# Attention scores and values as plain float32 products in a four-block transformer kernel

## The chip, the cores and the metric

The kernel runs on one core of one Trainium2 chip. The metric is the device time of one execution in microseconds (us). TensorE is called PE in the rows (PEld is its weight load), VectorE DVE, ScalarE ACT, GpSimd POOL, and the queue that issues the transfers SP.

## The reference

`x` has 16 sequences of 128 tokens of width 256, and `ctx` has the same shape. Four residual blocks follow one another, all in float32:

```
x = x + tanh(g_xattn[0]) * wkv(w, u, layernorm(x), ctx)
x = x + tanh(g_ffn[0])   * (relu(layernorm(x) @ sign(up).T * up_scale) @ sign(down).T) * down_scale * output_scale
h = layernorm(x)
q, k_new, v_new = h @ wq.T, h @ wk.T, h @ wv.T
k, v = concat(ctx, k_new), concat(ctx, v_new)          # 256 keys for 128 queries
x = x + tanh(g_xattn[1]) * softmax(q @ k.T / sqrt(256)) @ v @ wo.T
x = x + tanh(g_ffn[1])   * (1 shared expert + the top 3 of 7 routed experts, each silu(x @ W1) * (x @ Wg) @ W2)
```

The change touches the third block only: the products `q @ k.T` (scores) and `softmax @ v` (values).

## The kernel before

**Groups and passages.** The 16 sequences are worked in 8 groups of G = 2, so N = 256 tokens. The program of each engine is a row of passages of 25 slots. Passage g computes the experts of group g, the sign network and the attention ("layer") of group g + 1, and the recurrence ("wkv") of group g + 2. Passages -2 and -1 have no experts and fill the pipeline, and there ScalarE and GpSimd also split all weights. Passage 0, a loop over passages 1 to 5, passage 6 (no wkv) and passage 7 (experts alone) follow. The tables `AT` (passages with experts) and `START_AT` (passages -2 and -1), lines 40 to 107, give the slot in which each step stands; within a slot the order is experts, wkv, layer, weight splits. Each engine works through its own list in this order and waits on semaphores, so a step that waits holds up all that stands behind it on its engine.

**Split operands.** TensorE is given operands of type float32r. A float32 value is held as a part `hi` (a ScalarE copy into a float32r tile, `split_hi`, L632) and a part `lo` (value minus `hi`, on VectorE in `split_lo`, L913, or on GpSimd), and a product is written as three matrix products, hi by hi, lo by hi and hi by lo, accumulated in one bank (`accumulate`, L401; the profile puts each under L406). Transposes (L397, L502, L563) are plain float32 against an identity.

**The attention step.** The projections q, k and v land in the banks side 2, 1 and 0. The query is split into `qh`, `ql` (L705, L1075), the new keys into `kh[:, 1]`, `kl[:, 1]` (L708, L1079), the new values into `vh[:, 1]`, `vl[:, 1]` (L711, L1082). The context half of keys and values is loaded into `ctxT_a` and `ctx_a` (L324) and split by ScalarE (`kc_hi` L715, `vc_hi` L719) and GpSimd (`kc_lo` L841, `vc_lo` L845). In the rows all of `qh` and `ql` go by the names hid_hi and hid_lo, whose tiles they share, and `pth`, `ptl` by xh and xl. The scores are 3 times 4 matmuls of 128x128 weights by 256 columns (L554), then come the row maximum (L1085), exp (L723), transposes of the weights (L563), their split `pth`, `ptl` (L729, L1094), and the values, again 3 times 4 matmuls (L572).

**The loads.** `next_ctx` (L329) lets SP wait for both GpSimd splits and load the next context; `next_wkv` (L335) waits for `x1_ready` and loads the next vT and xw. In the queue each `next_ctx` stands ahead of a `next_wkv`, and the first of them stands behind all loads of weights (L377 to L380).

**The normalisations** are on ScalarE (`normalise`, L635), with the reciprocal root on GpSimd (L788).

Of the kernel before, what the change touches and what calls it, by code (L numbers as in the profile page):

```python
# [24 lines left out]
F32R = mybir.dt.float32r  # L25
# [4 lines left out]
P = 128  # L30
# [26 lines left out]
    "hid_ready": (23, 2, 3, 4), "hid_hi_ready": (24, 2, 3, 5), "x2h_ready": 8, "qh_ready": 9, "kh_ready": 11,  # L57
    "vh_ready": 13, "kc_hi": 3, "vc_hi": 0, "exp_p_done": 13, "pth_ready": 13, "att_scaled": 16, "oh_ready": 16,
# [3 lines left out]
    "ql_ready": 10, "kl_ready": 11, "vl_ready": 15, "max_ready": 13, "negmax_ready": 13, "rowinv_ready": 14,  # L62
    "ptl_ready": 15, "ol_ready": 18, "x3_ready": 19, "stat3_done": 19, "mv3_done": 19, "norm3_done": 22,
    "xml_ready": 23,

    "hid_lo_ready": (24, 1, 3, 3), "var2_done": 5, "rstd2_done": 6, "kc_lo": 4, "vc_lo": 6, "var3_done": 21,
# [29 lines left out]
    "hid_ready": (24, 0, 0, 1), "hid_hi_ready": (24, 0, 0, 4), "x2h_ready": 7, "qh_ready": 10, "kh_ready": 10,  # L96
    "vh_ready": 12, "kc_hi": 0, "vc_hi": 6, "exp_p_done": 10, "pth_ready": 13, "att_scaled": 16, "oh_ready": 19,
# [3 lines left out]
    "ql_ready": 14, "kl_ready": 15, "vl_ready": 21, "max_ready": 17, "negmax_ready": 17, "rowinv_ready": 21,  # L101
    "ptl_ready": 21, "ol_ready": 21, "x3_ready": 22, "stat3_done": 22, "mv3_done": 22, "norm3_done": 21,
    "xml_ready": 24,

    "hid_lo_ready": (24, 0, 0, 1), "var2_done": 5, "rstd2_done": 6, "kc_lo": 3, "vc_lo": 8, "var3_done": 21,
# [10 lines left out]
def flamingo_kernel(nc, x, ctx_in, ctxT_in, g_xattn, g_ffn, w_in, w_cols, u_cols, upT_in, downT_in, up_cols,  # L116
# [15 lines left out]
    with ctx:  # L132
# [78 lines left out]
        pth = xh[:].rearrange("p k (b t) -> p k b t", b=G)  # L211
        ptl = xl[:].rearrange("p k (b t) -> p k b t", b=G)
# [57 lines left out]
        dn_done ffn_scaled x2_ready kc_hi kc_lo vc_hi vc_lo q_done k_done v_done qh_ready ql_ready kh_ready  # L270
        kl_ready vh_ready vl_ready score_done max_ready negmax_ready exp_p_done rowinv_ready ptr_done
        pth_ready ptl_ready pv_done att_scaled otr_done oh_ready ol_ready wo_done x3_ready
# [45 lines left out]
        def _(sp):  # L318
# [5 lines left out]
            def load_ctx(g):  # L324
                for c in range(C):
                    sp.dma_start(ctxT_a[:, c], ctxT_g[:, c, group(g), :]).then_inc(s["ld_ctxT"], 16)
                sp.dma_start(ctx_a[:], ctx_g[:, group(g), :]).then_inc(s["ld_ctx"], 16)
# [64 lines left out]
        def _(pe):  # L392
# [97 lines left out]
            def wkv_slot(g, slot, at):  # L490
# [5 lines left out]
                if slot == at["ytr_done"]:  # L496
                    pe.wait_ge(s["y_ready"], g + 1)
                    wait(pe, s["kh_ready"], g)
                    wait(pe, s["kl_ready"], g)
# [17 lines left out]
            def layer_slot(f, slot, at, beside_wkv):  # L517
# [29 lines left out]
                if slot == at["score_done"]:  # L547
                    for ready in (s["qh_ready"], s["ql_ready"], s["kh_ready"]):
                        pe.wait_ge(ready, f + 1)
                    for i, (query, keys) in enumerate(((qh, kh), (ql, kh), (qh, kl))):  # L550
                        if i == 2:
                            pe.wait_ge(s["kl_ready"], f + 1)
                            pe.wait_ge(s["kc_lo"], f + 1)
                        last = accumulate([(side[2][:, b * 2 * T:(b + 1) * 2 * T], query[:, c, b * P:(b + 1) * P],  # L554
                                            keys[:, :, c, b]) for b in range(G) for c in range(C)], i, 3)
                    last.then_inc(s["score_done"], 1)
# [9 lines left out]
                if slot == at["pv_done"]:  # L566
                    for ready in (s["pth_ready"], s["vh_ready"], s["vl_ready"], s["vc_lo"]):
                        pe.wait_ge(ready, f + 1)
                    for i, (weights, values) in enumerate(((pth, vh), (pth, vl), (ptl, vh))):
                        if i == 2:  # L570
                            pe.wait_ge(s["ptl_ready"], f + 1)
                        last = accumulate([(side[0][:, b * D:(b + 1) * D], weights[:, part, b], values[:, part, b])  # L572
                                           for b in range(G) for part in range(2)], i, 3)
# [35 lines left out]
        def _(act):  # L609
# [22 lines left out]
            def split_hi(dst, src, done, scale=1.0):  # L632
                nc.scalar.activation(dst, src, ACT.Copy, scale=scale).then_inc(done, 1)  # L633

# [31 lines left out]
            def wkv_slot(g, slot, at):  # L666
# [14 lines left out]
                if slot == at["x1h_ready"]:  # L681
                    act.wait_ge(s["ltr1_done"], g + 1)
                    wait(act, s["pv_done"], g)
# [6 lines left out]
            def layer_slot(f, slot, at):  # L690
# [12 lines left out]
                if slot == at["qh_ready"]:  # L703
                    act.wait_ge(s["q_done"], f + 1)
                    split_hi(flat(qh), side[2][:], s["qh_ready"], scale=float(D) ** -0.5)  # L705
                if slot == at["kh_ready"]:
# [513 lines left out]
```

## Time and profile before

| | before |
|---|---|
| time, median of 3 runs | 519.68 us (518.98 to 519.99) |
| time of the profiled execution | 519.55 us |
| its span (first to last instruction) | 517.7 us |
| outside the span | 1.85 us |
| TensorE busy | 453.4 us, 88%, 3680 matmuls |
| VectorE busy | 358.9 us, 69% |
| GpSimd busy | 262.4 us, 51% |
| ScalarE busy | 242.3 us, 47% |
| mean granted clock of TensorE | 0.97 |

Busy times are shares of the whole span and say nothing of which engine others wait for; the timeline of each engine gives start, duration, the instruction, and in square brackets the idle time just before it with the instruction that ended it. A matmul's duration is longer than the distance to the next one, since matmuls overlap; what a matmul costs in a full stream is the distance between starts.

### The profile page before, as it was taken

Reading aid. Unit: us, or ns where it says so; the run is one execution under the profiler, and the core shown is the slowest. Engines: PE = TensorE matmul, PEld = TensorE weight load, DVE = VectorE, ACT = ScalarE, POOL = GpSimd, SP = SyncE. Lnnn points to the kernel's source line nnn. Section 1 sums busy time; section 2 is a strip of 40 time slices with the busy share of each in tenths; the row PEclk is TensorE's granted clock in tenths of the full one; section 3 lists DMA queues with packets and bytes.
Section 4 is the critical chain, followed back from the end, with each engine's and each line's share of the span. In section 5 each row is a group of like instructions: output and inputs, shape, how many; then the busy total and the mean of one; then the engine's idle time right before and its main releaser. Section 6 shows DMA issues by size and latency. Waiting matters only on the chain.

```text
span 517.7 us, 10208 instructions
## 1 busy us (share of the span) xinstructions
PE 453.4 (88%) x3680; PEld 441.8 (85%) x3680; DVE 358.9 (69%) x790; ACT 242.3 (47%) x496; POOL 262.4 (51%) x321
## 2 busy tenths in 40 slices
PE   0056463999999999999999999999999999999996
PEld 0045352999999999999999999999999999999896
DVE  4773662499748977697769965997489765666654
ACT  2247554634464445734563456344654445343231
POOL 2469797555455624582457435553456234513132
PEclk9997696799999999999999999999999999999999
DMA  5435254001100110011000200011001000000000
GB/s 162 144 102 163 82 170 134 1 1 43 42 21 1 42 42 22 0 41 41 0 20 14 63 5 20 0 41 41 20 0 41 0 21 2 1 2 19 2 1 20
DMA packets 26760, 20.53 MB, mean 40 GB/s; under 512 B 2928, under 2 KB 26736, under 8 KB 26736
## 3 DMA queue, kind: packets, MB, share of 16 engines
q1 hardware_dynamic: 26736, 20.21, 13.3%
q8 instruction: 14, 0.23, 0.2%
q14 instruction: 10, 0.08, 0.0%
HBM read 18.11 MB, written 2.10 MB: 39 GB/s over the span
## 4 chain that ended last, share of the span: by engine, by line
PE 49%; POOL 21%; issue 19%; DVE 5%; ACT 3%; DMA 1%; SPq 1%; POOLq 0%; DVEq 0%; ACTq 0%
PE h L406 20%; PE side L406 15%; PE expert_out L406 11%; POOL gated_lo L798 5%; POOL moe_lo L852 4%; PE side L397 3%; POOL hid_lo L803 2%; POOL p_state L814 2%; POOL rstd_f L788 2%; POOL kl L841 1%; ACT xfn L638 1%; POOL rstd_f L790 1%; DMA gates_raw<-in_output_scale 1%; POOL rstd_w L788 1%; DVE q_state L1033 1%
## 5 line engine op out<-in xcount | busy, mean ns | idle before, releaser
L798 POOL TENSOR_TENSOR gated_lo<-work,gated_hi 128x512 fp32r<-128x512 f32 x64 | 82.8, 1294 | 97.6 <-ACT gated_hi L623 97.6
L406 PE MATMUL h<-xmh,moe_hi 128*128 128x256 f32 x512 | 84.7, 288 | 2.7 <-ACT cmp L627 2.0
L406 PE MATMUL h<-xmh,moe_lo 128*128 128x256 f32 x512 | 82.1, 282 | 0.0
L406 PE MATMUL h<-xml,moe_hi 128*128 128x256 f32 x512 | 82.0, 282 | 0.0
L406 PEld LDWEIGHTS h<-xmh,moe_hi 128*128 128x128 f32 x512 | 70.2, 191 | 4.4 <-issue 4.2
L406 PEld LDWEIGHTS h<-xml,moe_hi 128*128 128x128 f32 x512 | 70.3, 191 | 0.0
L406 PEld LDWEIGHTS h<-xmh,moe_lo 128*128 128x128 f32 x512 | 70.2, 190 | 0.0
L803 POOL TENSOR_TENSOR hid_lo<-hid,hid_hi 128x512 fp32r<-128x512 f32 x32 | 41.5, 1297 | 55.5 <-ACT hid_hi L633 55.3
L992 DVE SCALAR_TENSOR_TENSOR work<-expert_out,wgt,work 128x256 f32<-128x256 f32 x112 | 48.9, 478 | 15.6 <-PE expert_out L406 13.8
L997 DVE SCALAR_TENSOR_TENSOR work<-work,h 128x512 f32<-128x512 f32 x64 | 43.4, 678 | 14.0 <-ACT work L617 14.0
L617 ACT ACTIVATE work<-h 128x512 f32<-128x512 f32 x64 | 38.0, 594 | 31.4 <-PE h L406 31.3
L623 ACT ACTIVATE gated_hi<-work 128x512 fp32r<-128x512 f32 x64 | 40.0, 626 | 24.8 <-DVE work L1002 24.7
L1002 DVE TENSOR_TENSOR work<-work,h 128x512 f32<-128x512 f32 x64 | 44.0, 687 | 7.8 <-PE h L406 1.2
L406 PE MATMUL expert_out<-moe_hi,gated_hi 128*128 128x256 f32 x256 | 43.4, 291 | 1.7 <-DVE work L992 1.7
L638 ACT ACTIVATE xfn<-x,rstd_f 128x256 f32<-128x256 f32 x32 | 17.5, 594 | 57.3 <-POOL rstd_f L790 57.3
L406 PE MATMUL expert_out<-moe_lo,gated_hi 128*128 128x256 f32 x256 | 41.0, 282 | 0.0
L406 PE MATMUL expert_out<-moe_hi,gated_lo 128*128 128x256 f32 x256 | 41.0, 282 | 0.0
L406 PEld LDWEIGHTS expert_out<-moe_hi,gated_hi 128*128 128x128 f32 x256 | 34.6, 189 | 2.1 <-issue 2.1
L406 PEld LDWEIGHTS expert_out<-moe_hi,gated_lo 128*128 128x128 f32 x256 | 35.1, 188 | 0.0
L406 PEld LDWEIGHTS expert_out<-moe_lo,gated_hi 128*128 128x128 f32 x256 | 35.0, 189 | 0.0
L652 ACT ACTIVATE hid<-side,up_col 128x256 f32<-128x256 f32 x56 | 23.6, 477 | 14.7 <-PE side L406 14.7
L1033 DVE RECIPROCAL q_state<-q_state 128x128 f32<-128x128 f32 x32 | 29.0, 928 | 0.0
(191 smaller groups left out, 917.0 us busy)
## 6 DMA issues: line engine op xcount, KB each, us to landing
xw<-in_x SPq DMA_DIRECT2D x8, 256.0 KB, 2.9
vT<-in_ctxT_in SPq DMA_DIRECT2D x16, 128.0 KB, 2.4
ctxT_a<-in_ctxT_in SPq DMA_DIRECT2D x16, 128.0 KB, 2.4
ctx_a<-in_ctx_in SPq DMA_DIRECT2D x8, 256.0 KB, 3.0
more_raw<-in_W SPq DMA_DIRECT2D x8, 256.0 KB, 2.9
out<-work SPq DMA_DIRECT2D x8, 256.0 KB, 2.2
work<-in_W SPq DMA_DIRECT2D x6, 256.0 KB, 3.1
more_raw<-in_Wg SPq DMA_DIRECT2D x4, 256.0 KB, 2.8
```

The source lines that it names most:

```text
L406: last = nc.tensor.matmul(dst, a, b, start=(part == 0 and i == 0), stop=(part == parts - 1 and i == len(steps) - 1), skip_group_check=True)
L617: nc.scalar.activation(act_buf[:, e % 2], bank_h1[e % 2][:], ACT.Tanh, scale=0.5).then_inc(s["tanh_done"], 1)
L623: nc.scalar.activation(flat(gated_hi[:, e % 2]), act_buf[:, e % 2], ACT.Copy).then_inc(s["ghi_ready"], 1)
L638: last = nc.scalar.activation(dst[:, b], src[:, b], ACT.Identity, scale=rv[:, 1, b:b + 1], bias=rv[:, 2, b:b + 1])
L652: last = nc.scalar.activation(hid[:, p % 2, k * N:(k + 1) * N], hidden_bank(f, p)[:, k * N:(k + 1) * N], ACT.Relu, scale=up_col[:, 2 * p + ...
L798: nc.gpsimd.tensor_tensor(flat(gated_lo[:, e % 2]), act_buf[:, e % 2], flat(f32(gated_hi[:, e % 2])), ALU.subtract).then_inc(s["glo_ready" ...
L803: nc.gpsimd.tensor_tensor(flat(hid_lo[:, p % 2]), hid[:, p % 2], flat(f32(hid_hi[:, p % 2])), ALU.subtract).then_inc(s["hid_lo_ready"], 1)
L852: nc.gpsimd.tensor_tensor(lo, ring[n % RING], f32(hi), ALU.subtract).then_inc(s["split_lo_done"], 1)
L992: last = nc.vector.scalar_tensor_tensor(acc[:, b], bank_out[:, b * D:(b + 1) * D], wgt[:, b, e:e + 1], (x23 if e == 0 else acc)[:, b], ALU ...
L997: nc.vector.scalar_tensor_tensor(act_buf[:, e % 2], act_buf[:, e % 2], 1.0, bank_h1[e % 2][:], ALU.add, ALU.mult).then_inc(s["act_done"], 1)
L1002: nc.vector.tensor_tensor(act_buf[:, e % 2], act_buf[:, e % 2], bank_h2[e % 2][:], ALU.mult).then_inc(s["gated_ready"], 1)
L1033: nc.vector.reciprocal(part, part).then_inc(s["den_inv"], 1)
```

## The change

The products of scores and of values take their operands as plain float32, and each is one accumulation of 4 matmuls in place of 3 times 4. So the splits of query, keys, values and attention weights go: per group 4 subtractions on VectorE, 2 on GpSimd and 2 copies on ScalarE. Four further ScalarE copies keep their place and write plain float32 tiles. The context is loaded straight into `keys[:, 0]` and `values[:, 0]`, and its next load waits for `score_done` and `pv_done`. The attention weights no longer lie in `xh`, so `x1h_ready` waits for `v_done`. No slot of a remaining step changes. The normalisations are not touched.

```diff
-        qh, ql = hid_hi[:, 0], hid_lo[:, 0]
-        ctxT_a = sb("ctxT_a", [P, C, G, T])
-        ctx_a = sb("ctx_a", [P, G, D])
-        kh = sb("kh", [P, 2, C, G, T], F32R)
-        kl = sb("kl", [P, 2, C, G, T], F32R)
-        vh = sb("vh", [P, 2, G, D], F32R)
-        vl = sb("vl", [P, 2, G, D], F32R)
+        query = hid[:, 1].rearrange("p (c n) -> p c n", c=C)
+        keys = sb("keys", [P, 2, C, G, T])
+        values = sb("values", [P, 2, G, D])
+        prob_t = sb("prob_t", [P, 2, G, T])
...
             def next_ctx(f):
-                sp.wait_ge(s["kc_lo"], f + 1)
-                sp.wait_ge(s["vc_lo"], f + 1)
+                sp.wait_ge(s["score_done"], f + 1)
+                sp.wait_ge(s["pv_done"], f + 1)
                 load_ctx(f + 1)
...
                 if slot == at["score_done"]:
-                    for ready in (s["qh_ready"], s["ql_ready"], s["kh_ready"]):
+                    for ready in (s["q_ready"], s["k_ready"]):
                         pe.wait_ge(ready, f + 1)
-                    for i, (query, keys) in enumerate(((qh, kh), (ql, kh), (qh, kl))):
-                        if i == 2:
-                            pe.wait_ge(s["kl_ready"], f + 1)
-                            pe.wait_ge(s["kc_lo"], f + 1)
-                        last = accumulate([...], i, 3)
+                    pe.wait_ge(s["ld_ctxT"], 16 * C * (f + 1))
+                    last = accumulate([(side[2][:, b * 2 * T:(b + 1) * 2 * T], query[:, c, b * P:(b + 1) * P],
+                                        keys[:, :, c, b]) for b in range(G) for c in range(C)], 0, 1)
...
                 if slot == at["pv_done"]:
-                    for ready in (s["pth_ready"], s["vh_ready"], s["vl_ready"], s["vc_lo"]):
+                    for ready in (s["pt_ready"], s["v_ready"]):
                         pe.wait_ge(ready, f + 1)
-                    for i, (weights, values) in enumerate(((pth, vh), (pth, vl), (ptl, vh))):
-                        if i == 2:
-                            pe.wait_ge(s["ptl_ready"], f + 1)
-                        last = accumulate([...], i, 3)
+                    pe.wait_ge(s["ld_ctx"], 16 * (f + 1))
+                    last = accumulate([(side[0][:, b * D:(b + 1) * D], prob_t[:, part, b], values[:, part, b])
+                                       for b in range(G) for part in range(2)], 0, 1)
...
-                    split_hi(flat(qh), side[2][:], s["qh_ready"], scale=float(D) ** -0.5)
+                    copy(flat(query), side[2][:], s["q_ready"], scale=float(D) ** -0.5)
...
-                    split_hi(flat3(kh[:, 1]), side[1][:], s["kh_ready"])
+                    copy(flat3(keys[:, 1]), side[1][:], s["k_ready"])
...
-                if slot == at["kc_hi"]:
...
-                    split_hi(flat3(kh[:, 0]), flat3(ctxT_a[:]), s["kc_hi"])
-                if slot == at["vc_hi"]:
...
-                    split_hi(flat(vh[:, 0]), flat(ctx_a[:]), s["vc_hi"])
...
-                if slot == at["kc_lo"]:
...
-                if slot == at["vc_lo"]:
...
-                if slot == at["ql_ready"]:
...
-                if slot == at["kl_ready"]:
...
-                if slot == at["vl_ready"]:
...
-                if slot == at["ptl_ready"]:
...
```

## Rows read from the trace of the kernel before

**Rows 1.** The page, part 1: busy us (share of the span) xinstructions.
```profile
PE 453.4 (88%) x3680; PEld 441.8 (85%) x3680; DVE 358.9 (69%) x790; ACT 242.3 (47%) x496; POOL 262.4 (51%) x321
```
**Rows 2.** The page, part 2: TensorE's busy tenths in 40 slices of the span.
```profile
PE   0056463999999999999999999999999999999996
```
**Rows 3.** Windows, TensorE alone: stretch, us, busy us (matmuls), granted clock, DMA share, GB/s.
```profile
150.53:205.60 55.07, 54.66 (x462) 1.00 0.08 25
...
426.20:474.00 47.80, 47.74 (x405) 1.00 0.01 2
```
**Rows 4.** Timeline of TensorE, passage 1: a wait of the full stream (start, us).
```profile
172.16 0.66 PE L397 MATMUL side<-ident,xfn 128*128 128x128 f32 x4 [0.24 <-ACT xfn L638]
```
**Rows 5.** Timeline of TensorE, passage 0: scores from 124.64, values from 131.22.
```profile
124.64 0.64 PE L406 MATMUL side<-kh,hid_hi 128*128 128x256 f32 x4
...
126.08 0.63 PE L406 MATMUL h<-xmh,moe_hi 128*128 128x256 f32 x4
...
131.22 0.64 PE L406 MATMUL side<-vh,xh 128*128 128x256 f32 x4
...
132.65 0.64 PE L406 MATMUL h<-xmh,moe_hi 128*128 128x256 f32 x4
```
**Rows 6.** Timeline of TensorE: four plain float32 transposes, and the last of them alone.
```profile
304.11 0.60 PE L397 MATMUL side<-ident,ea 128*128 128x128 f32 x4
...
304.43 0.27 PE L397 MATMUL side<-ident,ea 128*128 128x128 f32 x1
```
**Rows 7.** The chain that ended last, passage -1 (start us, us, what).
```profile
48.72 1.23 POOL kl L841
...
51.65 0.20 POOL rstd_f L782
...
54.18 0.52 ACT vh L633
...
56.18 1.64 DVE q_state L1015
...
60.54 2.05 DVE p_state L1026
...
62.73 1.27 POOL p_state L822
64.00 7.86 POOL moe_lo L852 x6
...
90.45 5.46 PE h L406 x24
```
**Rows 8.** Timelines of VectorE and GpSimd around that chain, and one scan later.
```profile
51.42 0.15 DVE L910 BATCH_NORM_AGGREGATE mv_f<-stat_f 128x2 f32<-128x6 f32 x1
...
55.45 1.28 POOL L852 TENSOR_TENSOR moe_lo<-more_raw,moe_hi 128x512 fp32r<-128x512 f32 x1
...
60.23 1.27 POOL L845 TENSOR_TENSOR vl<-ctx_a,vh 128x512 fp32r<-128x512 f32 x1
...
104.12 1.22 DVE L1015 TENSOR_TENSOR_SCAN q_state<-decay,ea 128x512 f32<-128x512 f32 x1
```
**Rows 9.** Windows, TensorE alone, at the first experts (columns as in Rows 3).
```profile
90.45:95.70 5.25, 5.25 (x24) 0.50 0.01 3
```
**Rows 10.** Two of the removed splits (one line of the source each): ns min/median/max.
```profile
L841 POOL TENSOR_TENSOR kl<-ctxT_a,kh x8: 1275/1290/1300, 48.7 to 439.5; 128x512 fp32r<-128x512 f32 x8
...
L914 DVE TENSOR_TENSOR kl<-side,kh x8: 621/678/693, 65.6 to 452.0; 128x512 fp32r<-128x512 f32 x8
```
**Rows 11.** Issues of transfers in SP's timeline, and the first reader of xw (VectorE).
```profile
79.80 0.92 SPq L326 DMA_DIRECT2D ctxT_a<-in_ctxT_in  x2
...
130.09 0.42 SPq L322 DMA_DIRECT2D xw<-in_x  x1
...
148.77 0.74 DVE L902 BATCH_NORM_STATS2 stat_w<-xw 128x6 f32<-128x256 f32 x2
```
**Rows 12.** The page, part 6: KB each, us from issue to landing.
```profile
xw<-in_x SPq DMA_DIRECT2D x8, 256.0 KB, 2.9
```

More of the change, by code:

```diff
@@ L55 @@
     "ltr3_done": 23,
[L57 to L58 removed]
+    "hid_ready": (23, 2, 3, 4), "hid_hi_ready": (24, 2, 3, 5), "x2h_ready": 8, "q_ready": 9, "k_ready": 11,
+    "v_ready": 13, "exp_p_done": 13, "pt_ready": 13, "att_scaled": 16, "oh_ready": 16,
     "xmh_ready": 23,
     "ffn_scaled": 6, "x2_ready": 6, "stat2_done": 6, "mv2_done": 6, "norm2_done": 7, "x2l_ready": 9,
[L62 to L63 removed]
+    "max_ready": 13, "negmax_ready": 13, "rowinv_ready": 14,
+    "ol_ready": 18, "x3_ready": 19, "stat3_done": 19, "mv3_done": 19, "norm3_done": 22,
     "xml_ready": 23,
[L66 removed]
+    "hid_lo_ready": (24, 1, 3, 3), "var2_done": 5, "rstd2_done": 6, "var3_done": 21,
     "rstd3_done": 22,
@@ L325, in load_ctx @@
                 for c in range(C):
-                    sp.dma_start(ctxT_a[:, c], ctxT_g[:, c, group(g), :]).then_inc(s["ld_ctxT"], 16)
-                sp.dma_start(ctx_a[:], ctx_g[:, group(g), :]).then_inc(s["ld_ctx"], 16)
+                    sp.dma_start(keys[:, 0, c], ctxT_g[:, c, group(g), :]).then_inc(s["ld_ctxT"], 16)
+                sp.dma_start(values[:, 0], ctx_g[:, group(g), :]).then_inc(s["ld_ctx"], 16)
             def next_ctx(f):
-                sp.wait_ge(s["kc_lo"], f + 1)
-                sp.wait_ge(s["vc_lo"], f + 1)
+                sp.wait_ge(s["score_done"], f + 1)
+                sp.wait_ge(s["pv_done"], f + 1)
                 load_ctx(f + 1)
@@ L497, in wkv_slot @@
                     pe.wait_ge(s["y_ready"], g + 1)
-                    wait(pe, s["kh_ready"], g)
-                    wait(pe, s["kl_ready"], g)
+                    wait(pe, s["k_ready"], g)
                     for b in range(G):
@@ L630, in expert_slot, with copy, split_hi @@
                     nc.scalar.activation(prb[:, 1], prb[:, 0], ACT.Exp).then_inc(s["r_exp"], 1)
-            def split_hi(dst, src, done, scale=1.0):
+            def copy(dst, src, done, scale=1.0):
                 nc.scalar.activation(dst, src, ACT.Copy, scale=scale).then_inc(done, 1)
+            def split_hi(dst, src, done):
+                nc.scalar.activation(dst, src, ACT.Copy).then_inc(done, 1)
             def normalise(dst, src, rv, i, count):
@@ L682, in wkv_slot @@
                     act.wait_ge(s["ltr1_done"], g + 1)
-                    wait(act, s["pv_done"], g)
+                    wait(act, s["v_done"], g)
                     split_hi(flat(xh[:]), side[2][:], s["x1h_ready"])
@@ L702, in layer_slot @@
                     split_hi(flat(xh[:]), side[0][:], s["x2h_ready"])
-                if slot == at["qh_ready"]:
+                if slot == at["q_ready"]:
                     act.wait_ge(s["q_done"], f + 1)
-                    split_hi(flat(qh), side[2][:], s["qh_ready"], scale=float(D) ** -0.5)
-                if slot == at["kh_ready"]:
+                    copy(flat(query), side[2][:], s["q_ready"], scale=float(D) ** -0.5)
+                if slot == at["k_ready"]:
                     act.wait_ge(s["k_done"], f + 1)
-                    split_hi(flat3(kh[:, 1]), side[1][:], s["kh_ready"])
-                if slot == at["vh_ready"]:
+                    copy(flat3(keys[:, 1]), side[1][:], s["k_ready"])
+                if slot == at["v_ready"]:
                     act.wait_ge(s["v_done"], f + 1)
-                    split_hi(flat(vh[:, 1]), side[0][:], s["vh_ready"])
-                if slot == at["kc_hi"]:
-                    act.wait_ge(s["ld_ctxT"], 16 * C * (f + 1))
-                    wait(act, s["score_done"], f)
-                    split_hi(flat3(kh[:, 0]), flat3(ctxT_a[:]), s["kc_hi"])
-                if slot == at["vc_hi"]:
-                    act.wait_ge(s["ld_ctx"], 16 * (f + 1))
-                    wait(act, s["pv_done"], f)
-                    split_hi(flat(vh[:, 0]), flat(ctx_a[:]), s["vc_hi"])
+                    copy(flat(values[:, 1]), side[0][:], s["v_ready"])
                 if slot == at["exp_p_done"]:
@@ L726, in layer_slot @@
                     last.then_inc(s["exp_p_done"], 1)
-                if slot == at["pth_ready"]:
+                if slot == at["pt_ready"]:
                     act.wait_ge(s["ptr_done"], f + 1)
-                    split_hi(flat3(pth), side[1][:], s["pth_ready"])
+                    copy(flat3(prob_t[:]), side[1][:], s["pt_ready"])
                 if slot == at["att_scaled"]:
@@ L1091, in layer_slot @@
                     nc.vector.reciprocal(row_inv[:], row_sum[:]).then_inc(s["rowinv_ready"], 1)
-                if slot == at["ptl_ready"]:
-                    dve.wait_ge(s["pth_ready"], f + 1)
-                    split_lo(flat3(ptl), side[1][:], flat3(f32(pth)), s["ptl_ready"])
                 if slot == at["ol_ready"]:
```

34 lines of the change are left out of this document (7 added, 27 removed).

## The prediction

> **What bounds the kernel now.** I read the busy shares first: TensorE is at 88% and nothing else above 69% [rows 1]. A share is an average, so the slices come next: TensorE is nearly idle at the start and full from about a fifth of the span to its end [rows 2]. The windows make that exact. A passage of the loop takes 55.1 us, of which TensorE is idle for 0.41 us [rows 3]. One of its few waits is 0.24 us for a normalised tile, ahead of any instruction that the change touches in that passage [rows 4]; passage 6, which holds the last attention step, has 0.06 us of idle time in 47.8 [rows 3]. So two rules hold. In passages 0 to 6, which hold seven of the eight attention steps, a microsecond of TensorE work is a microsecond of time, and work taken off the other engines is worth nothing. In the start, up to the first experts at 90.45 us, TensorE waits, and there I read the chain of waits: from 64 us on it is GpSimd, splitting weights one after the other [rows 7].
>
> The sums stand against the profiled execution, 519.55 us; the median of the runs is 519.68, 0.13 above it, so the two can be used for each other. About 0.2% (1 us) is what a measurement of this kernel can tell from no change.
>
> **Term 1, TensorE in passages 0 to 6.** Before, the scores take 126.08 - 124.64 = 1.44 us and the values 132.65 - 131.22 = 1.43 us, in a stream without gaps, each for 12 matmuls of 256 columns [rows 5]. That is 2.87 us for 24 passes through the array, 0.1196 us each. After, 8 plain float32 products do that work. No plain float32 product stands in this trace, so its price has to be bounded. The lower bound is one pass, 0.12 us. The other plain float32 work is the transposes: starts at 304.11 and, for the fourth, 304.43 give 0.107 us for 128 columns [rows 6], so 0.214 us for 256 columns if the price goes by the column. But a transpose only moves values and needs no partial products. The upper bound is four passes of which none hides its weight load, and a load is at most those 0.107 us: 4 x (0.1196 + 0.107) = 0.91 us. I take four passes of 0.1196 = 0.478 us. The kernel itself shows why: to get float32 accuracy out of this array it writes hi by hi, lo by hi and hi by lo, and omits only lo by lo. An engine that takes the full value has no reason to omit the fourth, and in the nearest row (a stream of 256 columns) the load of 128 columns is hidden. So 32 passes replace 24: 8 x 0.1196 = 0.96 us more per attention step, and over seven of them **+6.7 us**.
>
> The Trainium skill, FP8 and Floating Point Precision, TensorE Precision Notes, gives four passes for true FP32, the low-by-low product included, which speaks against this change; no run here shows it yet.
>
> **Term 2, work off VectorE, ScalarE and GpSimd in those passages.** Per step that is four subtractions of about 0.68 us on VectorE and two of 1.29 us on GpSimd [rows 10], and two ScalarE copies. All of it is hidden by TensorE's stream, which goes on at 0.12 us per matmul while they run. Worth 0, above 0 by no more than the 0.41 us of idle time per passage, and I expect none of that, since the wait of [rows 4] comes through the chain down product, VectorE, GpSimd, ScalarE, from which nothing is removed. What was hidden stays hidden: the remaining copies keep their slots, and their readers stand behind at least as much TensorE work as before.
>
> **Term 3, the start.** Three removed instructions lie near the chain of passage -1 [rows 7].
> - GpSimd's split of the context keys (48.72, 1.23 us) is on it by name. But the next thing behind it that matters, rstd_f at 51.65, needs the mean and variance that VectorE ends at 51.57 [rows 8]. VectorE is late next; the split is worth about 0.
> - ScalarE's copy of the context values (54.18, 0.52 us) stands ahead of the two exps and so of the first scan at 56.18. Without it the scan starts 0.52 us sooner, but then it runs beside GpSimd's split of 55.45 to 56.73 for all the longer. This scan took 1.64 us with 0.55 us of such company, where one without company took 1.22 [rows 8]: 0.42 lost in 0.55. With 1.07 us of company it would lose some 0.82. Net gain about 0.1 us.
> - GpSimd's split of the context values (60.23 to 61.50) runs beside the second scan (60.54, 2.05 us), which loses 0.83 us against 1.22. Without it that is gained: 0.8 us. The scan releases GpSimd's sum at 62.73, behind which the weight splits follow back to back.
>
> Together 0.9 us, between 0 (something else in the queue is late) and 0.52 + 0.83 + 1.23 = 2.6 us. The removed VectorE splits and the earlier maximum pull the exps of the first attention step, and behind them ScalarE's later weight copies, forward by more than that, so these do not become the bound. The first step's own products, 32 passes against 24, lie beside the splits and cost nothing. **-0.9 us.** TensorE starts into the first experts at 0.50 of its clock, the 1.2 GHz level, for 5.25 us after it had been idle much of the time [rows 9]; if the rise to 2.4 GHz falls 12 matmuls sooner or later against the work, that moves the end by about 5.25 / 2 - 1.44 = 1.2 us either way. It widens the range only.
>
> **Term 4, the loads.** `next_ctx` waits for the end of the value products instead of GpSimd's splits, and `next_wkv` is queued behind it. In passage 0 xw was issued at 130.09 [rows 11]; now its queue opens when the value products end, at 132.65 + 0.96 = about 133.6 on the clock of before, and six issues of 0.5 us put xw at about 136.2. It lands 2.9 us later [rows 12], or some 6 us if six loads share the way, by 142. Its first reader starts at 148.77 [rows 11]. Hidden, with 6 us to spare. The store of a group waits behind it but comes later still. In the start the first context load stood behind all weights, at 79.80 [rows 11], when the value products of that step were already done. Worth 0.
>
> **Sum.** 519.55 + 6.7 - 0.9 = **525.3 us**, 5.8 us slower.
>
> **Rivals.**
> - *Plain float32 is cheap.* If the engine takes a plain product at the column price of a transpose, 8 products take 1.71 us instead of 2.87, -1.16 us seven times, -8.1 us; at a single pass it is -1.91 seven times, -13.4 us. The time would be 510.5 or 505.2 us. It ends on the other side and decides from a product under 0.37 us (three passes and a little of the start's gain). For it: the plain transposes run at such a rate. Against it: the accuracy has to come from somewhere. Chance 0.13.
> - *The loads no longer hide.* A plain weight tile has to enter the array as a high and a low half. If one of the two loads per product is exposed, 0.107 us more for each of 8 products seven times, +6.0 us: 531.3 us. If both are, +12.0: 537.3 us. For it: 128 columns in a plain transpose cost 0.107 us, nearly what 256 columns cost in float32r, so there something besides columns is paid. Against it: the stream of [rows 5] hides a load of the same size. Chance 0.20, three parts in five of it for one load.
> - *A wait takes the place.* The late xw load reaches the head of the next passage. It needs over 6 us more than I give it. Chance 0.02.
> - *The change does not do what it says.* The normalisations on ScalarE that its description names are there already and are not touched, so nothing comes of them. That is certain and costs nothing; it is no case of its own.
>
> The Trainium skill, TensorE: Matmul & The Clock Gate, LDWEIGHTS (loading the stationary operand), gives a load as its columns over 1.2 GHz, 107 ns for 128. By that rule a transpose is bound by its load and 256 columns just cover one, which speaks for the forecast against the second rival; the 0.107 us of [rows 6] agrees.
>
> **How the numbers follow.** The forecast has 0.65. Its own range: passes without the overhead between them, 0.107 us, give 8 x (0.428 - 0.359) = 0.55 us per step, +3.9, less 2.6 in the start: 520.8. The top of it is +6.7 with no gain and the clock against it, 527.5. Upward the range takes in the second rival with one exposed load, 531.3, plus most of the 0.9 + 1.2 us from the start. Left out are the first rival (0.13) and the two-load case (0.08). Range **520.5 to 533 us**. Faster by over 0.2%: the first rival and nothing else, 0.13. Within 0.2%: low passes with the largest start gain, 0.03. Slower: 0.84.
>
> **What the profile after would show.** Right: scores and values of one step at about 1.9 us each in the stream, passages of 56.0 us, first experts near 89.5 us, VectorE about 22 us less busy and GpSimd about 20 us less (8 x 2 x 1.29), with the end unmoved by either. Wrong: a score group of four that takes under 1.4 us or over 2.2 us, an idle stretch of TensorE at the head of a passage that ends with xw, or a start that moved by more than 2.6 us.

## The result, and the profile after

| | before | after |
|---|---|---|
| median | 519.59 us (4 runs, 518.98 to 519.99) | 522.43 us (4 runs, 522.17 to 522.98) |
| profiled execution, its span | 519.55, 517.7 us | 522.39, 520.6 us |

The ratio is 1.0057, 95% interval 1.0040 to 1.0074: 2.8 us slower. The forecast was 525.3 us, the range 520.5 to 533. The sign and the place were right, the size was twice too large.

Parts 1 and 2 of the page of the changed kernel, which answer to [rows 1, 2]:

```profile
PE 457.4 (88%) x3616; PEld 443.3 (85%) x3616; DVE 343.2 (66%) x758; ACT 233.5 (45%) x480; POOL 238.6 (46%) x305
...
PE   0055563999999999999999999999999999999996
```

VectorE is 15.7 us less busy, GpSimd 23.8, ScalarE 8.8, and almost none of that shows in the time. (The forecast had 22 and 20 us for VectorE and GpSimd; the removed instructions account for 21.4 and 20.6, and the rest is others that took longer or shorter beside the other engine, most of all GpSimd's product of `eb` and vT, 2.07 us on average before and 1.38 after.) TensorE has 64 records fewer and is 4 us busier. The timeline of TensorE in passage 0 of the changed kernel, which answers to [rows 5], says why (start, duration, then the group of records):

```profile
123.80 1.89 PE L400 MATMUL side<-keys,hid 128*128 128x256 f32 x8
125.34 0.82 PE L400 MATMUL h<-xmh,moe_hi 128*128 128x256 f32 x4
125.99 0.63 PE L400 MATMUL h<-xmh,moe_lo 128*128 128x256 f32 x4
...
130.68 1.89 PE L400 MATMUL side<-values,prob_t 128*128 128x256 f32 x8
132.21 0.83 PE L400 MATMUL h<-xmh,moe_hi 128*128 128x256 f32 x4
132.88 0.64 PE L400 MATMUL h<-xmh,moe_lo 128*128 128x256 f32 x4
```

A plain float32 product is two records, so four products are x8. The start that follows them, 125.34, is not the end of their work: the group of four after it takes 0.65 us to the next start, not the 0.47 of its kind. So the score products take 125.99 - 0.47 - 123.80 = 1.72 us, that is 0.43 us per product or 0.215 per record. The value products take 132.88 - 0.47 - 130.68 = 1.73. Before it was 1.44 and 1.43. One attention step costs TensorE 0.57 us more.

The windows of TensorE in the changed kernel, for one passage of the loop (as [rows 3], one period from mark to mark; 453 records):

```profile
153.12:208.77 55.65, 55.34 (x453) 1.00 0.08 25
```

The first experts (as [rows 9] and the last row of [rows 7]), the first group of products behind them and the gates (95.82), the wait of [rows 4] (171.84), and the same mark in later passages, in the timeline of the changed kernel; the bracket of the mark is a wait of 0.16 us that stands there in every full passage:

```profile
90.10 1.20 PE L400 MATMUL h<-xmh,moe_hi 128*128 128x256 f32 x4 [0.78 <-ACT xmh L624]
...
95.82 0.64 PE L400 MATMUL side<-down_sign,hid_hi 128*128 128x256 f32 x4
...
153.12 0.72 PE L400 MATMUL h<-xmh,moe_hi 128*128 128x256 f32 x4 [0.16 <-ACT cmp L615]
...
171.84 0.66 PE L391 MATMUL side<-ident,xfn 128*128 128x128 f32 x4 [0.15 <-ACT xfn L629]
...
375.64 0.71 PE L400 MATMUL h<-xmh,moe_hi 128*128 128x256 f32 x4 [0.16 <-ACT cmp L615]
...
477.46 0.71 PE L400 MATMUL expert_out<-moe_hi,gated_hi 128*128 128x256 f32 x4 [0.62 <-DVE work L966]
```

The same marks in the timeline of the kernel before:

```profile
96.53 0.63 PE L406 MATMUL side<-down_sign,hid_hi 128*128 128x256 f32 x4
...
117.05 0.66 PE L397 MATMUL side<-ident,xfn 128*128 128x128 f32 x4 [0.25 <-ACT xfn L638]
...
153.39 0.71 PE L406 MATMUL h<-xmh,moe_hi 128*128 128x256 f32 x4 [0.17 <-ACT cmp L627]
...
373.86 0.71 PE L406 MATMUL h<-xmh,moe_hi 128*128 128x256 f32 x4 [0.17 <-ACT cmp L627]
...
474.56 0.71 PE L406 MATMUL expert_out<-moe_hi,gated_hi 128*128 128x256 f32 x4 [0.62 <-DVE work L992]
```

The marks give the ledger of the profiled executions: -0.35 us up to the first experts, +0.08 in passage 0, +2.05 over the four periods to 375.64 (0.51 each), +1.12 over the last two attention steps, together **+2.9 us**. The span grew by 2.9. Passage 0 grew by only 0.08 for two reasons. TensorE's clock rose earlier against its work: the first group of products behind the gates began at 95.82 instead of 96.53, of which 0.35 is the earlier start and 0.36 the clock. And the wait for the normalised tile, 0.25 us at 117.05 before, is not there after, which is about the 0.13 that is left. The 0.51 per period is the 0.57 of the products less 0.06: the wait of [rows 4] is 0.15 instead of 0.24.

### The profile page after: what moved, and what is told of

Same layout as the page of the kernel before. It is cut to its first block, busy times and chain, and to the rows that moved or that the text cites. A ratio compares the mean times of both kernels' runs of the same rounds, so it can differ in the third digit from the quotient of the medians.

```text
span 520.6 us, 9996 instructions
## 1 busy us (share of the span) xinstructions
PE 457.4 (88%) x3616; PEld 443.3 (85%) x3616; DVE 343.2 (66%) x758; ACT 233.5 (45%) x480; POOL 238.6 (46%) x305
## 4 chain that ended last, share of the span: by engine, by line
PE 51%; issue 20%; POOL 18%; DVE 5%; ACT 3%; DMA 1%; SPq 1%; POOLq 0%; DVEq 0%; ACTq 0%
PE h L400 20%; PE side L400 15%; PE expert_out L400 11%; POOL gated_lo L781 5%; POOL moe_lo L826 4%; PE side L391 3%; POOL hid_lo L786 2%; POOL p_state L797 2%; POOL rstd_f L771 2%; DMA gates_raw<-in_output_scale 1%; POOL rstd_f L773 1%; ACT xfn L629 1%; DVE q_state L1007 1%; POOL rstd_w L771 1%; PE side L495 1%
## 5 line engine op out<-in xcount | busy, mean ns | idle before, releaser
L781 POOL TENSOR_TENSOR gated_lo<-work,gated_hi 128x512 fp32r<-128x512 f32 x64 | 84.8, 1325 | 112.1 <-ACT gated_hi L611 112.1
L400 PE MATMUL h<-xmh,moe_hi 128*128 128x256 f32 x512 | 87.4, 293 | 2.7 <-ACT cmp L615 1.9
L400 PEld LDWEIGHTS h<-xmh,moe_hi 128*128 128x128 f32 x512 | 71.3, 191 | 5.1 <-issue 4.2
```

The costliest lines, as they stand in the source:

```text
L400: last = nc.tensor.matmul(dst, a, b, start=(part == 0 and i == 0), stop=(part == parts - 1 and i == len(steps) - 1), skip_group_check=True)
L781: nc.gpsimd.tensor_tensor(flat(gated_lo[:, e % 2]), act_buf[:, e % 2], flat(f32(gated_hi[:, e % 2])), ALU.subtract).then_inc(s["glo_ready" ...
```

## The experiments

Every time stands against the kernel before, run on the same chip: 519.47 us (scores or values alone, splits kept, no lo parts), 519.56 (the wait moved, one pass, 64 columns, GpSimd's queue in the kernel before) and 519.40 (the others). Single runs of it went from 518.3 to 521.3 us, and the longer of them tend to have the lower mean granted clock, so half a microsecond between two medians says little by itself; the distance between two marks of the loop is the same within 0.07 us in the periods compared of each run, and within 0.02 in the kernel before, and most of what follows rests on it.

**1. Scores alone plain, and values alone plain.** The edit is the change's own, restricted to one of the two products with its splits, its load and its waits.

```diff
-                    for i, (query, keys) in enumerate(((qh, kh), (ql, kh), (qh, kl))):
+                    last = accumulate([... query ... keys[:, :, c, b] ...], 0, 1)
```

> Only the scores are plain float32; the values keep their three float32r passes. Theory A (a plain product takes four passes of 256 columns at full clock, 0.43 us, against 0.36 us for three float32r ones, and in seven steps a microsecond of TensorE is a microsecond of time): 4 products cost 1.72 us instead of 1.44, so +0.28 seven times, +2.0, less at most 0.35 in the start: 521.2 to 521.6 us against 519.6 before, with the plain score group 1.72 us long. Rival B (the extra time is a fixed cost of going from plain float32 to float32r and back, or comes from the later loads): scores alone bring another share than half of the +2.8 us, and the group after the scores starts late.

> Only the values are plain float32; the scores keep their three float32r passes. Theory A: +0.28 us seven times, +2.0, less the start's gain, which by my reading comes from the context values' split on GpSimd and so falls here: 521.2 to 521.6 us. Rival B: the sum of the two halves is not the whole (+2.8 us); Rival C (the loads that now wait for the end of the value products are late): the head of each passage grows here and not with the scores alone.

Measured: 521.71 us (ratio 1.0046, 1.0032 to 1.0061) and 521.58 us (1.0042, 1.0028 to 1.0056). The period of the loop is 55.43 us in both (marks 153.07 and 374.80, 153.47 and 375.20), against 55.12 before and 55.63 after: +0.31 each, the product's 0.28 and a few hundredths of waits. Each half brings about the same; there is no fixed price for going over to plain float32 and back, and the value products, with the later loads behind them, cost no more than the scores. So rival B's fixed price falls, and so does rival C.

But the halves are not the whole, as rival B has it in its second form: 0.62 us per period together against 0.51, and 2.2 + 2.1 = 4.4 us of time against 2.8, 1.5 us apart where the three intervals together allow about 1.4. The timelines of TensorE show the part that lies in the period, the scores alone first (compare 0.16 and 0.15 in the changed kernel, 0.17 and 0.24 in the one before):

```profile
208.50 0.72 PE L404 MATMUL h<-xmh,moe_hi 128*128 128x256 f32 x4 [0.26 <-ACT cmp L621]
...
227.21 0.66 PE L395 MATMUL side<-ident,xfn 128*128 128x128 f32 x4 [0.16 <-ACT xfn L635]
```
```profile
208.93 0.71 PE L403 MATMUL h<-xmh,moe_hi 128*128 128x256 f32 x4 [0.17 <-ACT cmp L622]
...
227.72 0.66 PE L394 MATMUL side<-ident,xfn 128*128 128x128 f32 x4 [0.26 <-ACT xfn L636]
```

The wait for the normalised tile shrinks with the splits of query and keys and not with those of values and weights; with the scores alone another wait, for ScalarE's copy, grows by as much. Only with both sets gone are both waits short, 0.31 us in place of 0.41. The rest of the difference in time, some 0.8 us, is not in these periods and stays open.

**2. The removed splits made all the same.** Into tiles that no product reads.

```diff
+                if slot == at["kc_lo"]:
+                    pool.wait_ge(s["kc_hi"], f + 1)
+                    nc.gpsimd.tensor_tensor(spare[:, 2], flat3(keys[:, 0]), f32(spare[:, 0]), ALU.subtract)...
...
-                    for ready in (s["pt_ready"], s["v_ready"]):
+                    for ready in (s["pt_ready"], s["v_ready"], s["vl_ready"], s["vc_lo"], s["ptl_ready"]):
```

> The changed kernel with all eight removed splits per step still made, in their old slots and with their old waits, into tiles that no product reads. Theory A: TensorE's work is that of the changed kernel; only the start's gain (0.35 us) and the 0.09 us per passage that one wait of TensorE lost are given back: 522.8 to 523.3 us against 522.4. Rival D (the relief of VectorE, ScalarE and GpSimd is worth microseconds in the full passages and hides a plain product dearer than it looks): 524 us or more.

Measured: 527.18 us (1.0147, 1.0132 to 1.0163), 4.8 us over the changed kernel, a miss that looks like rival D. The trace shows otherwise. In the timeline of TensorE of this run the value products stand behind a wait that the kernel before had only ahead of its last third:

```profile
130.91 0.64 PE L405 MATMUL expert_out<-moe_hi,gated_lo 128*128 128x256 f32 x4
131.74 1.96 PE L405 MATMUL side<-values,prob_t 128*128 128x256 f32 x8 [0.19 <-DVE xl L908]
```

From 130.91 to 131.74 is 0.83 us where 0.47 is usual. In three passes the subtraction of the attention weights had the first two passes as cover; one accumulation has none. I had built a stall into the experiment, so it was made again with that wait moved to the output projection:

```diff
-                    for ready in (s["pt_ready"], s["v_ready"], s["vl_ready"], s["vc_lo"], s["ptl_ready"]):
+                    for ready in (s["pt_ready"], s["v_ready"], s["vl_ready"], s["vc_lo"]):
...
                     pe.wait_ge(s["oh_ready"], f + 1)
+                    pe.wait_ge(s["ptl_ready"], f + 1)
```

> As the kernel with the splits kept, whose value products all waited for the subtraction of the attention weights, 0.5 us per step of idle and restart in its trace; here that wait stands at the output projection instead. Theory A: 527.2 - 7 x 0.5 = 523.7, and with the start it may be 523 to 524 us, so the kept splits cost about 1 us against 522.4. Rival D (VectorE and GpSimd work is worth microseconds in the full passages): still over 525 us, with the passages near 56.2 us instead of 55.7.

Measured: 524.21 us (1.0085, 1.0071 to 1.0099). The period is 55.80 us (154.40 to 377.60), 0.17 over the changed kernel. TensorE's timeline has both waits longer again:

```profile
173.21 0.66 PE L396 MATMUL side<-ident,xfn 128*128 128x128 f32 x4 [0.24 <-ACT xfn L636]
...
210.18 0.72 PE L405 MATMUL h<-xmh,moe_hi 128*128 128x256 f32 x4 [0.25 <-ACT cmp L622]
```

The 0.24 is what the kernel before had; the 0.25 is not, that wait was 0.17 there. So the relief of the other engines is worth at most 0.17 us per period, 1 us over the six periods after passage 0. In the profiled execution 0.6 more lies in the start (first experts at 90.72 instead of 90.10) and 0.66 in passage 0, together somewhat more than the 1.8 between the medians. The run came 0.2 us over the range of theory A. Rival D's size falls; a small part of it stands.

**3. The relief without the price.** Three passes stay, the lo parts are not made. The small terms of both products are left out of the result.

```diff
-                    for i, (query, keys) in enumerate(((qh, kh), (ql, kh), (qh, kl))):
+                    for i, (query, keys) in enumerate(((qh, kh), (qh, kh), (qh, kh))):
```

> The kernel before with its three float32r passes per product, but no lo parts of query, keys, values and attention weights are made: the hi parts are read in their place, so the small terms of these two products are left out of the result (hi by hi is added three times). The two ScalarE copies of the context stay. Theory A: only the start's gain and the shortened wait, 0.3 to 0.9 us: 518.7 to 519.3 us against 519.6. Rival D: 518 us or less.

Measured: 518.95 us over 11 runs, ratio 0.9992 (0.9979 to 1.0005): not to be told from no change. The period is 55.05 us (152.97 to 373.16), 0.07 under the kernel before, and the first experts began at 90.38. VectorE is 17.3 us less busy and GpSimd 23.4, and that is worth half a microsecond of time or less.

**4. One pass each.** The cross terms of both products are left out of the result; the waits for the lo parts stay and now stand ahead of the only pass.

```diff
-                    for i, (query, keys) in enumerate(((qh, kh), (ql, kh), (qh, kl))):
+                    for i, (query, keys) in enumerate(((qh, kh),)):
-                        if i == 2:
+                        if i == 0:
```

> The kernel before with all its splits, but the scores and the values are one float32r pass each, hi by hi; the two cross terms of both products are left out of the result. It tests that a microsecond of TensorE is a microsecond of time, downwards. Theory A: 16 of 24 passes of 0.1196 us go, 1.91 us seven times, -13.4 us: 506.2 us against 519.6. Rival E (another engine is close behind TensorE and takes over, VectorE at 69% first): less than half of it comes, 513 us or more, and TensorE's idle time per passage grows from 0.4 to over 1.3 us.

Measured: 509.40 us (0.9800, 0.9785 to 0.9815), -10.2 us, between the two. The period is 53.51 us (152.98 to 367.02), 1.61 shorter than before, where 1.91 of work went. Of the missing 0.30, 0.24 is again the subtraction of the attention weights, for which the single pass had to wait: the values start 0.71 us after the group ahead of them, where 0.47 is usual. The timelines show it, VectorE's row first:

```profile
130.89 0.69 DVE L914 TENSOR_TENSOR xl<-side,xh 128x512 fp32r<-128x512 f32 x1
...
131.02 0.64 PE L406 MATMUL expert_out<-moe_hi,gated_lo 128*128 128x256 f32 x4
131.73 0.71 PE L406 MATMUL side<-vh,xh 128*128 128x256 f32 x4
```

The first experts came 1.2 us later than before (91.66), 0.6 of it there already at 38 us, ahead of any changed work. 7 x 1.61 - 1.2 = 10.1. TensorE is busy for 53.04 of 53.50 us of a period even so: no other engine was close to taking over.

**5. How wide a plain product has to be.** The scores cut into products of 64 and then of 128 columns; the columns stay, the weight loads multiply.

```diff
-                                        keys[:, :, c, b]) for b in range(G) for c in range(C)], 0, 1)
+                                        query[:, c, b * P:(b + 1) * P], keys[:, k, c, b, j * W:(j + 1) * W])
+                                       for b in range(G) for k in range(2) for j in range(T // W) for c in range(C)], 0, 1)
```

> The changed kernel with the plain score products cut from 4 of 256 columns into 16 of 64 columns: the columns are the same, the weight loads are four times as many. Theory A (four passes over the columns, loads hidden as long as the passes over one half of the weights last at least as long as one load, 0.107 us): a record of 64 columns would be load-bound, 32 records of about 0.11 us, 3.4 us in place of 1.72 per group, so +1.7 us seven times, +12 us: 534 us. Rival F (a load costs nothing at any width): 522.4 us. Rival G (loads and passes go one after the other even at 256 columns and the 0.43 us contain them): more than 4 us per group.

> The changed kernel with the plain score products cut from 4 of 256 columns into 8 of 128. The 64-column run gave 0.112 us per record (3.58 us for 32 records), so a record there is bound by its weight load. Theory A: a record is one load hidden behind two passes over its columns; at 128 columns the two passes take 0.107 us, just the length of a load, so 16 records of 0.107 to 0.112 us, 1.72 to 1.8 us per group, as at 256 columns: 522.4 to 523 us. Rival G (load and passes one after the other): 16 records of 0.16 us or more, 2.6 us per group, +6 us: 528 us or more.

Measured: 539.51 us (1.0388, 1.0368 to 1.0407; single runs 535.2 to 540.7; theory A had 534) and 523.55 us (1.0077, 1.0054 to 1.0100). The score groups in the two timelines, 64 columns first, with the groups after them:

```profile
123.73 3.68 PE L400 MATMUL side<-keys,hid 128*128 128x64 f32 x32
127.22 0.72 PE L400 MATMUL h<-xmh,moe_hi 128*128 128x256 f32 x4
127.78 0.64 PE L400 MATMUL h<-xmh,moe_lo 128*128 128x256 f32 x4
```
```profile
124.81 1.95 PE L400 MATMUL side<-keys,hid 128*128 128x128 f32 x16
126.52 0.72 PE L400 MATMUL h<-xmh,moe_hi 128*128 128x256 f32 x4
127.07 0.63 PE L400 MATMUL h<-xmh,moe_lo 128*128 128x256 f32 x4
```

Less 0.47 for the group behind, that is 3.58 us for 32 records and 1.79 for 16: 0.112 us per record at either width, and 0.215 at 256 columns. A record has a floor of 0.112 us that does not depend on its columns at 128 and fewer, and at 256 columns it costs what two passes over them would cost at full clock (2 x 0.107), with nothing on top. The floor is read as the weight load, of which each record has one. So the weight load is hidden at 256 columns, just covered at 128, and bare at 64; rivals F and G fall. Why three runs at 64 columns lie 3 to 5 us above the profiled one is open; that one agrees with its period (57.47 us, 1.84 over the changed kernel, seven times 12.9). The median at 128 columns lies 1.1 us over the changed kernel, above the 523 of theory A; its period is 55.67, 0.04 over, and its first experts came at 90.80, 0.7 later.

**6. GpSimd's queue in the start.** Only one table is changed, in the kernel before and in the changed one. The expectations count five splits; two of these stood in slot 22 already, and three entries change:

```diff
-LO_AT = (..., 40, 44, 45, 45, 46, 47, 47, 48)
+LO_AT = (..., 40, 44, 47, 47, 47, 47, 47, 48)
```

> The kernel before with five weight splits of GpSimd moved in the start from slots 20 to 22 to slot 22 of passage -1, so that the two reciprocal roots of the last normalisation come ahead of them. It tests that GpSimd's queue sets the end of the start. Theory A: the root is two splits (2.5 us) sooner and ScalarE, free from 81.9 us on, follows; TensorE reaches the first experts 1.5 to 2.5 us sooner: 517 to 518 us. Rival H (what was late in the start is the loads and ScalarE's copies, GpSimd only seems so): no change, 519.6 us.

> The changed kernel with the five late weight splits of GpSimd moved as in the run that moved them in the kernel before (which came 2.2 us sooner than before). Theory A: start and full passages add up: 522.4 - 2.2 = 520.2 us, with first experts near 88 us and passages of 55.6 us. Rival (the change's relief and this move are the same microseconds): 521 us or more.

Measured: 517.38 us for the kernel before so ordered (0.9958, 0.9944 to 0.9972), which is faster than both kernels, and 520.50 us over 12 runs for the changed one (1.0016, 1.0004 to 1.0029), 1.9 us under the change alone. GpSimd's queue in the start was what the first experts waited for; the first of them came at 88.15 and 88.64 us in these profiles. Start and periods add up, within the spread: the change costs 2.8 us in one order and 3.1 in the other. GpSimd's timeline in the kernel before so ordered, where the reciprocal root of the last normalisation ends at 82.0 instead of 84.3 us:

```profile
79.39 1.27 POOL L852 TENSOR_TENSOR moe_lo<-work,moe_hi 128x512 fp32r<-128x512 f32 x1
80.61 0.20 POOL L782 TENSOR_TENSOR rstd_f<-mv_f,eps 128x2 f32<-128x2 f32 x1
...
81.80 0.19 POOL L790 TENSOR_TENSOR rstd_f<-rstd_f 128x2 f32<-128x2 f32 x1
```

Going one further, a sixth split and two ScalarE copies, did not help:

```diff
-LO_AT = (..., 40, 44, 45, 45, 46, 47, 47, 48)
+LO_AT = (..., 40, 47, 47, 47, 47, 47, 47, 48)
-HI_AT = (..., 44, 44, 45, 48)
+HI_AT = (..., 44, 47, 47, 48)
```

> The kernel before with six GpSimd splits and two ScalarE copies of weights moved behind the last normalisation of passage -1. In the run with five splits moved the root waited 1 us for one more split and ScalarE's two normalisations stood behind a copy that waited for a load. Theory A: another 0.5 to 1.2 us, 516.2 to 516.9 us. Rival: the copies and splits that now come later hold up the first experts' gates, and the time is 517.4 us or more.

Measured: 518.46 us over 12 runs (0.9979, 0.9966 to 0.9992), over the limit of the rival: not the further gain of theory A. First experts at 88.42 us. The loss is one wait of TensorE in the first experts, 1.48 us, which the run with three entries moved does not have. TensorE's and ScalarE's rows of this run, and ScalarE's row of the other:

```profile
97.36 0.72 PE L406 MATMUL h<-xmh,moe_hi 128*128 128x256 f32 x4 [1.48 <-ACT cmp L627]
```
```profile
95.34 1.09 ACT L638 ACTIVATE p_state<-xw,rstd_w 128x256 f32<-128x256 f32 x2 [2.81 <-POOL rstd_w L790]
```
```profile
92.71 1.09 ACT L638 ACTIVATE p_state<-xw,rstd_w 128x256 f32<-128x256 f32 x2 [0.44 <-POOL rstd_w L790]
```

The copy that TensorE waits for stands on ScalarE behind a normalisation, and that waited for a reciprocal root which GpSimd ended at 95.25 us instead of 92.61, behind three weight splits. A root behind splits again, one normalisation later.

**7. The collision in the start.** In the changed kernel a weight split moved up into the place of the removed one and ran beside VectorE's add of x2.

```diff
-LO_AT = (12, 15, 18, 22, 23, 25, 28, 31, 32, ...)
+LO_AT = (12, 15, 18, 22, 23, 25, 31, 31, 32, ...)
```

> The changed kernel with one weight split of GpSimd moved from slot 3 to slot 6 of passage -1, so that it no longer runs beside VectorE's add of x2. Theory A (the gain in the start was smaller than forecast because the split that moved up into the place of the removed one collides with that add, 1.59 us instead of 1.12): the add takes about 1.1 us again, the last mean and variance of x2 end some 0.4 us sooner, and the first experts start 0 to 0.4 us sooner: 522.0 to 522.4 us. Rival: the add stays at 1.5 us or more.

Measured: 523.00 us over 6 runs (1.0063, 1.0044 to 1.0081), no faster than the change alone. The add behaved as expected, and more, but another instruction paid. VectorE's timelines, the changed kernel first and then this run (L1038 is the add, L993 the denominator of the recurrence):

```profile
49.19 1.59 DVE L1038 TENSOR_TENSOR x<-x 128x512 f32<-128x512 f32 x1
...
55.94 2.14 DVE L989 TENSOR_TENSOR_SCAN q_state<-decay,ea 128x512 f32<-128x512 f32 x1 [4.08 <-ACT eb L669]
58.11 0.69 DVE L993 TENSOR_TENSOR q_state<-q_state,eb 128x512 f32<-128x512 f32 x1
...
60.73 1.21 DVE L1000 TENSOR_TENSOR_SCAN p_state<-decay,ea 128x512 f32<-128x512 f32 x1
```
```profile
49.83 0.69 DVE L1038 TENSOR_TENSOR x<-x 128x512 f32<-128x512 f32 x1
...
57.86 1.59 DVE L993 TENSOR_TENSOR q_state<-q_state,eb 128x512 f32<-128x512 f32 x1
```

GpSimd's split beside the first scan, in the changed kernel and in this run:

```profile
55.73 1.27 POOL L826 TENSOR_TENSOR moe_lo<-more_raw,moe_hi 128x512 fp32r<-128x512 f32 x1
```
```profile
56.70 2.20 POOL L826 TENSOR_TENSOR moe_lo<-more_raw,moe_hi 128x512 fp32r<-128x512 f32 x1
```

From the start of x2's scaling to GpSimd's sum behind the second scan it was 14.07 us before (48.66 to 62.73), 13.98 in the changed kernel (48.46 to 62.44) and 13.98 here (49.11 to 63.09). The collision was moved, not removed. The first experts came at 91.39 us, 1.3 later than in the changed kernel; 0.65 of that was there before x2's scaling, where TensorE's clock was low in this run (see term 3 below), and the other 0.64, behind the sum, stays open.

## Why the prediction was right in sign and too large

**What bounds the kernel** was read rightly. The price of a TensorE microsecond in the full passages was paid in the period (0.57 of work, 0.51 of time), and came back when work was taken away wherever no wait took its place. Half the change cost about half, a little more in the period (0.31 of 0.51).

**Term 1 is where the size went wrong: +6.7 us forecast, 7 x 0.57 = +4.0 measured.** The time is that of four passes (two at half the column rate would look the same), and the transposes' rate was misleading, so the first rival falls. The mis-sized term is the length of a pass. I took 0.1196 us, the distance of two float32r matmuls, for each of the four. But that distance is 256 columns at full clock and 0.013 us between two records; a plain product has no such gap between its passes, and even its two records stand 0.215 us apart, twice 0.107. That was the low end of the forecast's own range (0.107 us per pass, +3.9 us), and the centre should have been nearer to it. The second rival, bare weight loads, falls at 256 columns and is true at 64.

The Trainium skill, FP8 and Floating Point Precision, TensorE Precision Notes, has true FP32 as four passes. By it the 0.43 us for 256 columns is four times 0.107, which agrees. TensorE: Matmul & The Clock Gate of the Trainium skill, LDWEIGHTS (loading the stationary operand), gives 107 ns for a load of 128 columns; the floor of 0.112 us per record at 64 and 128 columns agrees within 5%.

**Term 2** was forecast at 0 and is 0.06 us per period in the changed kernel (0.07 in the run without lo parts, 0.17 where the splits were kept), about 0.4 us in all: I had reasoned that the wait of [rows 4] came through a chain from which nothing is removed, but it fell from 0.24 to 0.15 and returned with the splits. The halves show which: it is 0.16 where only the splits of query and keys are gone, and 0.26 where only those of values and weights are.

**Term 3: -0.9 forecast, -0.35 measured, and most of that is not the change.** What I had written of the two scans came true: the first took 2.14 us and the second 1.21. What I missed stands in front of them. With the key split gone GpSimd began its next weight split 0.9 us sooner, and VectorE's add, which took 1.12 us before, took 1.59 beside it; and GpSimd's sum started 0.50 us after the second scan ended instead of 0.13. +0.47 and +0.37 ate most of 0.9: from x2's scaling to the sum the gain is 0.09 us. GpSimd's split beside the add:

```profile
48.98 1.26 POOL L826 TENSOR_TENSOR moe_lo<-more_raw,moe_hi 128x512 fp32r<-128x512 f32 x1
```

Ahead of x2's scaling the two profiled executions differ in TensorE's clock. Its windows, the kernel before first (stretch, us, busy us, granted clock, DMA share, GB/s):

```profile
45.50:48.00 2.50, 2.38 (x10) 0.50 0.64 197
```
```profile
45.50:48.00 2.50, 1.41 (x10) 1.00 0.54 157
```

The changed kernel stood 0.3 us behind at 38 us, ahead of any changed work, and at x2's scaling 0.2 us ahead, for the last group of four products in front of it took 0.74 us at the 2.4 GHz level and 1.22 at 1.2 GHz. That the change did this is not shown: the changed kernel with 128 columns and the one with a split moved later had the low level there too (0.50 and 0.55), and their first experts came at 90.80 and 91.39. So the change's own gain in the start is 0.1 to 0.2 us, and the clock can move the start by half a microsecond besides. In the first experts the clock moved the end by 0.36 us, inside the 1.2 allowed.

**Term 4** was right to 0.3 us. In passage 0 the queue opened at 132.80 and issued xw at 135.95 (forecast 136.2); its reader began at 148.51. The loads then took 3.5 us instead of 2.9 to land, and nothing waited.

With the terms as measured: 519.55 + 4.0 - 0.35 - 0.36 - 0.4 = 522.4 us, for 522.39 in the profiled execution. All of them are read from the same two executions, so the sum closes; it proves none of them by itself.

Of the signs set for the profile after, a step's products took 1.72 us and not 1.9, the passage 55.63 and not 56.0, and the first experts came at 90.10 and not 89.5: each on the side that was forecast, with the forecast too far. The time fell into the range because its low end took 0.107 us for a pass; the centre took 0.1196.

## What to carry to other kernels

Splitting float32 operands by hand into three reduced passes beats the engine's own float32 on TensorE time (0.36 against 0.43 us per 128x128x256 product), and where TensorE is the bound the vector work that the split costs is nearly free (0.06 to 0.17 us of a passage of 55). The plain product may pay where another engine is the bound; no run here tried that. In this kernel it wanted at least 128 moving columns per 128 of weights. Price a multi-pass instruction by its columns, not by the distance between simple ones. In the part of a kernel that fills the pipeline, look at the order of one engine's queue first: moving three entries of a table gave 2.2 us, more than all the relief of this change.

## What the runs showed of the hardware that was not expected

- A plain float32 product appears as two records, each with one weight load and the time of two passes over the columns: 0.215 us per record at 256 columns, 0.112 at 128 and at 64.
- A VectorE instruction with both inputs in SBUF that starts beside a running GpSimd subtraction waits for its end and then takes nearly its own time. The scan at 55.94 beside a split that ran to 57.0 took 2.14 us, 1.06 of company and 1.08 of its own; the one of [rows 7] at 60.54 beside a split to 61.50 took 2.05, 0.96 and 1.09; the add at 49.19 beside a split to 50.24 took 1.59, 1.05 and 0.54. Alone the scan takes 1.21 and the add 0.69. It goes the other way too: in experiment 7 GpSimd's split at 56.70, beside a scan that ran to 57.82, took 2.20 us instead of 1.27. I had scaled a loss by the overlap and come out near; the rule is simpler. The Trainium skill, SBUF — State Buffer, SBUF: two separate sides, calls it an exclusive lock on a shared port pair, held for a whole instruction, which these four agree with.
